# The forward half of a Hartley-domain convolution rebuilt around 64x64 row tiles and VectorE block turns

## The diff under test

Each load now brings pairs of image rows, 1 KB from each of two adjacent channels' row pairs, into one of three buffers in place of two. The first matmul works on 64 rows at a time, in four 64x64 tiles of the array. VectorE transposes its result in 32x32 blocks from PSUM to SBUF in one instruction for half an image, and the second stage runs in four 64x64 tiles too, then VectorE turns its result. The border sums are expanded into functions of the frequencies: those of the columns on VectorE, those of the rows on GpSimd. The coefficients come from eight matmuls in 32x32 tiles, and the taps lie on partitions, so that ScalarE applies them. Images 0 to 5 are smoothed on GpSimd as before; images 6 and 7 go through the channel mixing raw, as two further columns (80 columns in place of 64), and VectorE adds their shares afterwards. The inverse half keeps its matmuls and its stores' sizes; its loops are unrolled. The core of the added code:

```diff
+            by_pair = x.rearrange("n (k g) h w -> n k (g h w)", g=2).rearrange("n k (q e) -> n q k e", e=2 * H)
+
+            def load(n, hs):
+                u = n % RING
+                if n >= RING:
+                    sp.wait_ge(s1_done, (n - RING) * 2 + hs + 1)
+                for m in range(2):
+                    k = slice(8 * m + 4 * hs, 8 * m + 4 * hs + 4)
+                    sp.dma_start(x_ring[:, u, k, :, :].rearrange("q k r w -> q k (r w)"),
+                                 by_pair[n, :, k, :]).then_inc(x_here[u][hs], 16)
+
+            sp.dma_start(k_lt[:, :], lt_in).then_inc(lt_here, 16)
...
+            def stage1(n, hs, r):
+                u = n % RING
+                if r == 0:
+                    pe.wait_ge(x_here[u][hs], 32 * (n // RING) + 32)
+                    if n >= 1:
+                        pe.wait_ge(y_done, 2 * n - 1 + hs)
+                for m in range(2):
+                    for g in range(2):
+                        k = 8 * m + 4 * hs
+                        last = mm(ps[64 * m:64 * m + 64, 2 * hs + g, :], k_lt[64 * g:64 * g + 64, 64 * r:64 * r + 64],
+                                  x_ring[64 * g:64 * g + 64, u, k:k + 4, r, :], start=(r == 0), stop=(r == 1))
+                if r == 1:
+                    last.then_inc(s1_done, 1)
+
+            def stage2(n):
+                u = n % 2
+                if n == 0:
+                    pe.wait_ge(t2_here, 16)
+                pe.wait_ge(y_done, 2 * n + 2)
+                if n >= 1:
+                    pe.wait_ge(d_done, n)
+                    pe.wait_ge(kb_done, n)
+                for s in range(S):
+                    for wb in range(4):
+                        for ipar in range(2):
+                            for m in range(2):
+                                at = 16 * ipar + 8 * s
+                                last = mm(ps[64 * ipar:64 * ipar + 64, B_S2 + m, 128 * s:128 * s + 128],
+                                          k_t2[64 * m:64 * m + 64, wb, s, :],
+                                          y_sb[64 * m:64 * m + 64, u, wb, at:at + 8, :],
+                                          start=(wb == 0), stop=(wb == 3))
+                last.then_inc(s2_done, 1)
+
+            def logits(n):
+                if n == 0:
+                    pe.wait_ge(taps_here, 48)
+                pe.wait_ge(d_done, n + 1)
+                mm(ps[0:NTG, B_S2, LOGIT:LOGIT + 1], conv_sb[:, :], data[0:C, n % 2, 2, 0:1],
+                   start=True, stop=True).then_inc(logit_done, 1)
+
+            def select(n):
+                pe.wait_ge(taps_done, n + 1)
+                mm(ps[:, B_S2 + 1, SELECT:SELECT + C], k_tap[:, O_SEL:], taps_by_c[:, :],
+                   start=True, stop=True).then_inc(sel_done, 1)
+
+            def coefficients(n):
+                if n == 0:
+                    pe.wait_ge(coef_here, 80)
+                pe.wait_ge(kb_done, n + 1)
+                if n >= 1:
+                    pe.wait_ge(terms_done, n)
+                    pe.wait_ge(row_coef_done, n)
+                for cl in range(4):
+                    mm(ps[32 * cl:32 * cl + 32, B_COEF, 0:NINT], kb[32 * cl:32 * cl + NT, :],
+                       k_coef[32 * cl:32 * cl + NT, 0:NINT], start=True, stop=True)
+                for cl in range(4):
+                    r = 32 * (cl ^ 1)
+                    last = mm(ps[32 * cl:32 * cl + 32, B_COEF + 1, 0:NCOL + NROW], kb[r:r + NT, :],
+                              k_coef[r:r + NT, NINT:], start=True, stop=True)
+                last.then_inc(coef_done, 1)
 
             pe.wait_ge(idle_ready, 1)
...
+            for n in range(N):
+                stage1(n, 0, 0)
+                if n >= 2:
+                    coefficients(n - 2)
+                stage1(n, 0, 1)
+                if n >= 1:
+                    stage2(n - 1)
+                stage1(n, 1, 0)
+                if n >= 1:
+                    logits(n - 1)
+                stage1(n, 1, 1)
+                if n >= 1:
+                    select(n - 1)
+            coefficients(N - 2)
+            stage2(N - 1)
             keep_busy(2)
-            stage2(N - 1, 1, 0)
-            filter_logits(N - 1)
-            for quarter in (1, 2, 3):
-                stage2(N - 1, 1, quarter)
+            logits(N - 1)
+            keep_busy(2)
+            select(N - 1)
+            keep_busy(2)
             coefficients(N - 1)
...
+            for hi in range(2):
+                for bh in range(2):
+                    for b in range(5 * bh, 5 * bh + 5):
+                        for q in range(Q):
+                            at = (b % 5) * 8 * NCOLS
+                            grp = (hi * Q + q) * B10 + b
+                            for s in range(S):
+                                last = mm(ps[q * C:(q + 1) * C, B_MIX + 2 * hi + bh, at:at + 8 * NCOLS],
+                                          w_sb[:, s * GRP + grp, :], mixin[:, grp, 1 - s:3 - s, :, :],
+                                          start=(s == 0), stop=(s == 1))
                     last.then_inc(mix_done, 1)
 
             def turn(n):
-
...
+            def spread_taps(n):
+                act.wait_ge(logit_done, n + 1)
+                act.wait_ge(tanh_done, n + 1)
+                nc.scalar.activation(tanh_sb[0:NTG, :], ps[0:NTG, B_S2, LOGIT:LOGIT + 1], ACT.Tanh,
+                                     bias=bn[0:NTG, 1:2], scale=bn[0:NTG, 0:1]).then_inc(tanh_done, 1)
+                act.wait_ge(tanh_done, n + 2)
+                nc.scalar.mul(taps_by_c[:, :], spreads[:, :], tanh_sb[:, 0:1]).then_inc(taps_done, 1)
+
+            def keep_kb(n):
+                act.wait_ge(sel_done, n + 1)
+                nc.scalar.copy(kb[:, :], ps[:, B_S2 + 1, SELECT:SELECT + C]).then_inc(kb_done, 1)
...
+            def turn_rows(n, hs):
+                dve.wait_ge(s1_done, 2 * n + hs + 1)
+                if n >= 2:
+                    dve.wait_ge(s2_done, n - 1)
+                nc.vector.transpose(view(y_sb[:, n % 2, 0, 0, 8 * hs:8 * hs + 1], (1, 8), (KINDS * HC, 4), (HC, 32)),
+                                    view(ps[:, 2 * hs, 0:1], (1, 1024))).then_inc(y_done, 1)
+
+            def turn_columns(n):
+                dve.wait_ge(s2_done, n + 1)
+                if n >= 2:
+                    dve.wait_ge(row_step, 3 * (n - 2) + 1)
+                nc.vector.transpose(data[:, n % 2, :, :].rearrange("p a k -> p (a k)"),
+                                    view(ps[:, B_S2, 0:1], (HC, SLOTS), (512, 2), (1, HC))).then_inc(d_done, 1)
+
+            def products(n):
+                u = n % 2
+                dve.wait_ge(coef_done, n + 1)
+                coef = lambda bank, at, *dims: view(ps[:, B_COEF + bank, at:at + 1], *dims)
+                here = lambda slot, kind, *dims: view(data[:, u, slot, kind:kind + 1], *dims)
+                tt(view(terms[:, u, 0, 0:1], (1, 2), (TERMS * B10, FRQ), (TERMS, B10)),
+                   here(2, 0, (B10, 2), (KINDS, FRQ), (1, B10)), coef(0, 0, (PLANE, 2), (B10, FRQ), (1, B10)), ALU.mult)
+                dve.wait_ge(row_coef_done, n + 1)
+                tt(view(col_prod[:, 0, 0:1], (8 * FRQ, 2), (8, FRQ), (1, 4)), here(2, 20, (0, 2), (KINDS, FRQ), (1, 4)),
+                   coef(1, 0, (8 * FRQ, 2), (8, FRQ), (1, 4)), ALU.mult)
+                tt(view(col_prod[:, 0, 4:5], (8, 2 * FRQ), (2, 2), (1, 2)), here(0, 20, (0, 2 * FRQ), (KINDS, 2), (2, 2)),
+                   coef(1, 4, (8, 2 * FRQ), (2, 2), (1, 2)), ALU.mult).then_inc(col_step, 1)
+                dve.wait_ge(col_step, 2 * n + 1)
+                tr(coef(0, QFN, (1, 2 * FRQ)), col_prod[:, :, :], AX.X, ALU.add).then_inc(col_step, 1)
+                dve.wait_ge(col_step, 2 * n + 2)
+                tt(view(terms[:, u, 0, 2:3], (1, 2), (TERMS * B10, FRQ), (TERMS, B10)),
+                   view(k_basis[:, 0, 0:1], (PLANE, 2), (B10, FRQ), (1, B10)),
+                   coef(0, QFN, (FRQ, 2), (1, FRQ), (0, B10)), ALU.mult).then_inc(terms_done, 1)
+
+            def total(n):
+                dve.wait_ge(terms_done, n + 1)
+                dve.wait_ge(row_done, n + 1)
+                if 2 <= n < BLURRED + 2:
+                    dve.wait_ge(acc_done, n - 1)
+                tr(xht[:, n % 2, :], terms[:, n % 2, :, :], AX.X, ALU.add).then_inc(xht_done, 1)
+
+            def raw(n):
+                i, u = n - BLURRED, n % 2
+                dve.wait_ge(xht_done, n + 1)
+                plus, minus = xht[:, u, 0:GRP], xht[:, u, GRP:]
+                tt(eo_raw[:, i, :, 0], plus, minus, ALU.subtract).then_inc(raw_done, 1)
+                tt(eo_raw[:, i, :, 1], plus, minus, ALU.add).then_inc(raw_done, 1)
+                tt(eo_raw[:, i, :, 2], minus, plus, ALU.subtract).then_inc(raw_done, 1)
+                dve.wait_ge(raw_done, 3 * i + 3)
+                dve.wait_ge(zeroed, 2)
+                for cl in (2, 3):
+                    last = place_raw(nc.vector.tensor_copy, i, cl)
+                last.then_inc(placed_dve, 1)
+
+            turn_rows(0, 0)
```

(281 more changed lines are left out.)

636 lines of the change are left out of this document (249 added, 387 removed).

## What the kernel has to compute

```python
# layer 0: a 3x3 filter whose taps depend on the image's channel means
pooled = x.mean(axis=(2, 3))
lf = tanh(batchnorm(pooled @ conv_w.T)).reshape(N, G, 1, 9, 1)      # G = 8 groups of 4 channels
low = sum over the 9 taps of reflect-padded shifts of x, weighted by lf
x = (low * (inside_all + 1) - inside_all * gap) * lamb_l + x * (lamb_h + 1)
# layer 1: a Hartley transform, 20x20 modes mixed over the channels, and back
x_ht = dht_2d(x)
out_ht[:, :, :20, :20] = compl_mul2d(x_ht[:, :, :20, :20], w1)
y = dht_2d(out_ht) / (H * W)
y = gaussian_smoothing_4d(y)        # also over images and channels, edges repeated, radius 4
return y * mask                     # a mask on the columns
```

## The kernel as it stood

| what | value |
|---|---|
| device time, median of 3 | 187.73 us (186.94 to 189.27) |
| span of the profiled execution | 186.4 us |
| busy TensorE matmul, weight loads, VectorE, ScalarE, GpSimd | 168.5, 104.8, 88.1, 81.4, 39.8 us |
| first forward matmul begins | 12.03 us |
| first mixing matmul begins | 115.61 us |
| 64 to 80 us: busy matmul, VectorE, ScalarE, GpSimd | 15.86, 12.16, 9.58, 4.39 us of 16.00 |
| 16 to 32 us: rate of the transfers | 323 GB/s |
| granted TensorE clock in 64 to 80 us | 1.00 |

### Its profile

One profiled execution on the slowest core, in us unless ns is written; L12 is line 12 of the kernel. 1 busy time (PEld: TensorE's weight loads), 2 busy tenths in 40 slices (PEclk: granted clock), 3 DMA queues, 4 the chain that ended last, 5 costly groups with the idle time before them and its releaser, 6 DMA issues.

```text
span 186.4 us, 4676 instructions
## 1 busy us (share of the span) xinstructions
PE 168.5 (90%) x1906; PEld 104.8 (56%) x1906; DVE 88.1 (47%) x189; ACT 81.4 (44%) x149; POOL 39.8 (21%) x21
## 2 busy tenths in 40 slices
PE   6689999999999999999999995898999999999900
PEld 3124664656656565565658674884775676585400
DVE  0000418438697585975645997102334433433410
ACT  2138794564655646556452117122334334343300
POOL 8993000303508034080420330000000000000000
PEclk9999999999999999999999699999999999999975
DMA  6998999999867636500000000000589998999996
GB/s 173 291 280 265 323 313 337 295 352 292 239 190 225 213 102 199 163 0 0 0 0 2 0 0 0 7 4 4 172 295 317 312 336 293 340 340 313 340 340 230
DMA packets 27509, 36.79 MB, mean 197 GB/s; under 512 B 788, under 2 KB 19388, under 8 KB 27492
## 3 DMA queue, kind: packets, MB, share of 16 engines
q1 hardware_dynamic: 27492, 36.54, 62.3%
HBM read 19.76 MB, written 16.78 MB: 196 GB/s over the span
## 4 chain that ended last, share of the span: by engine, by line
PE 78%; DVE 6%; DMA 5%; ACT 3%; issue 2%; SPq 1%; DVEq 0%
PE ps L374 17%; PE ps L544 16%; PE ps L406 11%; PE ps L384 10%; PE ps L523 7%; PE ps L502 6%; DMA x_ring<-x 5%; PE ps L393 3%; PE ps L394 3%; PE ps L480 3%; ACT mixin L600 2%; DVE xht L798 2%; PE ps L415 2%; PE ps L362 1%; PE ps L427 1%
## 5 line engine op out<-in xcount | busy, mean ns | idle before, releaser
L374 PE MATMUL ps<-x_ring,k_wide 128*64 128x512 f32 x128 | 37.5, 666 | 2.9 <-DMA x_ring<-x 2.9
L612 ACT COPY y_sb<-ps 128x448 f32<-128x448 f32 x32 | 29.6, 930 | 10.4 <-PE ps L384 10.4
L607 ACT COPY freq<-ps 128x512 f32<-128x512 f32 x32 | 18.7, 586 | 31.1 <-PE ps L374 30.6
L544 PE MATMUL ps<-cols,k_wide 128*64 128x330 f32 (+1 forms) x192 | 30.2, 464 | 0.0
L384 PEld LDWEIGHTS ps<-k_wide,freq 128*128 128x128 f32 x128 | 14.0, 145 | 26.5 <-issue 25.4
L406 PEld LDWEIGHTS ps<-k_wide,y_sb 128*128 128x128 f32 x192 | 23.2, 191 | 7.3 <-ACT y_sb L612 4.2
L406 PE MATMUL ps<-k_wide,y_sb 128*128 128x44 f32 x192 | 24.5, 280 | 0.6 <-ACT y_sb L612 0.2
L384 PE MATMUL ps<-k_wide,freq 128*128 128x128 f32 x128 | 21.9, 296 | 0.1
L907 POOL TENSOR_TENSOR spread<-parts,k_wide 128x960 f32<-128x960 f32 (+2 forms) x6 | 10.2, 1692 | 50.2 <-DVE parts L804 50.2
L544 PEld LDWEIGHTS ps<-cols,k_wide 128*64 128x64 f32 x192 | 13.3, 136 | 12.6 <-issue 4.7
L575 ACT COPY rows<-ps 128x330 f32<-128x330 f32 (+1 forms) x24 | 11.1, 462 | 18.2 <-PE ps L544 18.2
(11 more groups left out here) (66 smaller groups left out, 137.8 us busy)
## 6 DMA issues: line engine op xcount, KB each, us to landing
out<-rows SPq DMA_DIRECT2D x16, 640.0 KB, 4.9
out<-rows SPq DMA_DIRECT2D x8, 768.0 KB, 6.7
w_sb<-mix_w SPq DMA_DIRECT2D x2, 960.0 KB, 10.0
x_ring<-x SPq DMA_DIRECT2D x2, 512.0 KB, 5.4
k_wide<-wide SPq DMA_DIRECT2D x1, 533.0 KB, 8.2
x_ring<-x SPq DMA_DIRECT2D x15, 0.5 KB, 8.5
k_wide<-wide SPq DMA_DIRECT2D x1, 225.0 KB, 2.9
k_narrow<-narrow SPq DMA_DIRECT2D x1, 206.2 KB
```

The costliest lines, as they stand in the source:

```text
L374: last = nc.tensor.matmul(ps[half * 64:half * 64 + 64, g % 2, :], const(O_LT, (1, 64)), x_ring[:, u, at:at + G1 // 2 * H], start=True, sto ...
L544: last = nc.tensor.matmul(ps[64 * g:64 * g + 64, B_F[k % 3], 0:nt * NW], const(O_LH + s * H + r * H // 2, (1, H // 2)), cols[:, u, 6 * g:6 ...
L607: nc.scalar.copy(freq[:, g % 2, :], ps[:, g % 2, :]).then_inc(freq_out, 1)
L612: nc.scalar.copy(view(y_sb[:, u, 0, g * G1:g * G1 + 1], (1, G1 // 2), (G1 // 2, 2), (C, NP)), view(ps[:, 2 + g % 2, 0:1], (128, G1 // 2), ...
```

## Forecast, written ahead of the run

TensorE was taken to bound the forward half, the inverse half keeping its matmuls and stores. 187.7 us less 22 for the steps, less 2 at the forward half's end, plus 1 for mixing and shares, gave 165 us, range 155 to 178.

## Timing with the edit

The changed kernel took 175.24 us (median of 4, 174.33 to 177.29) beside 188.5 us for the kernel before (median of 4, 186.94 to 189.75): a ratio of 0.93, 95% interval 0.9213 to 0.9388. Some executions of either kernel are over 1.5% longer than its fastest, and the ratios here leave these out, so a ratio can differ a little from that of the two medians. The profiled execution took 175.69 us with a span of 173.9 us.

| point | before | after | ahead by |
|---|---|---|---|
| third image's first-stage step begins | 29.12 us | 22.95 us | 6.2 us |
| eighth image's step begins | 86.57 us | 68.63 us | 17.9 us |
| eighth image's step ends | 98.03 us | 78.61 us | 19.4 us |
| mixing begins | 115.61 us | 100.58 us | 15.0 us |
| first matmul of the inverse half | 122.19 us | 109.83 us | 12.4 us |

A forecast was written before the change was run, and what follows sets the result against it.

The forecast's parts named there:

- main mechanism: Forward half: TensorE bounds it at 11.4 us per image; transposes and narrow second stage, about 5.7 us of that, go.
- The four tiles: Forward half, TensorE: four 64x64 tiles run at once in the first stage (4.0 us) and second stage (about 2.0 us).
- TensorE's own work: Forward half, per image: stages, coefficients of about 1.1 us and taps of 0.4 us need 7.5 us of TensorE.
- The rival, tiles only two at once: Stages one and two cost 6 us more per image, period 14.7 us, time about 213 us; chance of slower 0.08.
- The step: Forward half, one image's period: 8.7 us, 2.7 us less than before, 22 us over eight images.
- The 1.2 us of waiting: Forward step: waiting added to TensorE's 7.5 us per image, after VectorE beside GpSimd and GpSimd's row borders were named.
- The turns: VectorE, per image: about 3.3 us, estimated from 240 elements of PSUM in 393 ns, beside products and sums.
- The step that failed: End of the forward half: loses part of its serial chain, gains border steps and a GpSimd backlog; 2 us off.
- The wider mixing: Channel mixing, together with VectorE's shares: gives 1 us back.
- The start: Start of the kernel: stays near 12 us.

## Looking back

### Why the forecast was right, and where it was not

The forecast was 165 us, in a range of 155 to 178; 175.24 us was measured, beside 188.5 before. Direction and main mechanism held; the wait within a step had another cause, some sizes were off, and one step went the other way.

**The main cause.** The kernel is faster because TensorE's work in the forward half fell from 11.4 to 7.0 us per image: the transposes through TensorE and the narrow second stage went to VectorE's block turns and to four tiles at a time. With 3.6 us of idle matmuls per step put on TensorE (a step of 10.57 us), everything else of the change in place, the kernel took 186.59 us against 187.06 for the kernel before timed beside it, a ratio of 1.0006. So the rest of the change (larger loads, fewer ScalarE copies, raw images, the longer end of the forward half) brings nothing net while TensorE is nearly as loaded as it was. Of these parts the raw images alone were undone by themselves: then the kernel took 179.53 us, so they keep about 4 us.

**The four tiles.** The forecast took the first stage at 4.0 us, four groups of about 1 us; a group took 1.02 us at full clock, and the new second stage about 1.75 us where 2.0 was forecast. TensorE's own work came to 7.0 us, where 7.5 was forecast. The rival, tiles only two at once, fell with that. The Trainium skill says as much (TensorEngine Tiling (Array Packing), Key Properties: tiles operate independently and can run in parallel); the trace agrees, by the 1.02 us.

**The step.** Forecast 8.7 us; at full clock 8.45 us, over the third to eighth image 9.3 on average. The 1.2 us of waiting was near the 1.42 measured, but that is luck, for its reason was another: the forecast put it on contention with GpSimd and on the row borders. The contention is real in the kernel before (the 40x128 product took 2.15 us beside a GpSimd operation, 0.28 after the last image without one), but VectorE's turns took 1845 to 1945 ns in all sixteen cases, beside GpSimd or not. What paced the step was a loop through both engines, in which TensorE's tap matmul waited for the turn of the second stage, and that turn stood behind the sum of the image before. With those two swapped on VectorE, and no work changed, the step was 7.67 us and the kernel 167.08 us. The turns themselves were sized too small: two of 1.91 and one of 0.71 us are 4.5 us, where 3.3 was estimated; the row behind that estimate (393 ns for 240 elements) gives 4.2 for all three, and 3.4 for the two large ones alone. Of the rate, the Trainium skill (Vector Engine (DVE) Microarchitecture Reference, 3.8 The reshape front-end and per-opcode configuration) says that the block transpose sustains one element per cycle per lane. By its clock of 0.96 GHz (5.2 Measured stream behaviour on trn2, on the same page) 1024 elements would be an estimated 1.07 us; the trace has 1.91 us for 1024 and 0.71 for 512, and the measurement decides.

**Half clock and one clearing.** Not in the forecast at all: the third to fifth step took 9.0, 9.4 and 10.2 us and the eighth 9.9 us. In the fourth, GpSimd cleared an output buffer for 6.9 us ahead of its share of a sum, and TensorE waited 2.40 us. In the others TensorE ran in part at half clock (1.2 of 2.4 GHz; granted clock 0.50 from 41.4 to 46 us, 0.51 from 68.6 to 73.5 us), each time after waits of 1.1 to 2.4 us; other waits of 1.4 us were followed by none. Against 8.45 us each, these four steps cost 4.9 us. With two idle matmuls put into each step's wait, the third to eighth step ran at full clock in the one profile taken, but that kernel took 175.3 us all the same: its first loads came later, and its last second stage and its mixing ran at half clock.

**The step that failed.** The forecast took 2 us off the end of the forward half; it grew by 4.4 us. The words were that it loses part of its serial chain, "the copies for mixing" among it. Those copies grew instead: four on ScalarE of 2.76 us, one after the other, until 98.1 us, though the last sum was done at 91.6. In the kernel before, two engines had shared them, and were done in 4.4 us:

```profile
111.05 4.21 DVE L595 COPY mixin<-acc 32x960 f32<-32x960 f32 x4
111.04 4.42 ACT L600 ACTIVATE mixin<-acc 32x480 f32<-32x480 f32 x4 [7.76 <-DVE acc L831]
```

In the new kernel ScalarE alone moves all 1440 elements of each of the four parts, in 11.1 us, while VectorE idles from 93.4 us on. With three of the four left out, mixing began 8.0 us sooner after the last image's tap matmul and ran at full clock (6.11 us instead of 8.47), and the kernel took 164.51 us (one run), near the forecast. The wider mixing, forecast with VectorE's shares at 1 us more, cost 2.7 us, most of it through that clock: without the three copies it cost 0.3. VectorE's shares lengthened the inverse step, 6.87 us instead of 6.49, yet the inverse half with its stores took as long as before.

**The start.** Forecast unchanged. The first matmul of all began at 7.57 us, against 5.50 before; the 12.03 us in the table ahead of the forecast is the first on the chain of waits, not the first of all. The third image's step began 6.2 us sooner, where two lighter steps at the forecast 2.7 us make 5.4.

In sum: 23 us forecast (22 in the steps, 2 at the end, less 1). In the profiles 19.4 were won by the end of the steps, 4.4 lost at the end and 2.7 in the mixing: about 12.5, 10 us short. The end of the forward half (6.4 us worse than forecast) and the mixing (1.7 us worse), that is, the copies and the half clock behind them, make up the most. The 175.24 us lie near the upper end of the range.

### What to carry to other kernels

When work leaves the engine that sets the pace, add up the engine that receives it as carefully, and put its order of instructions beside the loop of waits: here a swap of two VectorE instructions brought 8 us. Look at the copies between two stages as a chain of their own; here one engine did four in a row while the others were idle, and mixing could have begun 8 us sooner without three of them. An idle pacing engine may cost twice, once for the wait and once for the clock behind it.

### What the runs showed of the hardware

- Less work came with a slower kernel: with three quarters of the transposes of six images left out, a single wait of 1.23 us was followed by about 86 us at half clock (1.2 of 2.4 GHz), with TensorE busy throughout, and 219.05 us in all (one run). In the kernel after, the half-clock stretches of the forward half were over in 3 to 7 us. Why one lasted and the others did not was not found.
- A 32x32 block turn from PSUM took 1.91 us for 128x1024 and 0.71 us for 128x512, so 1.9 and 1.4 ns per element; the larger one writes at a stride of 16 elements. Whether the stride is why wasn't tried.
- A ScalarE copy of 32x1440 that writes every fourth element took 2.76 us, 1.9 ns per element; a plain 128x512 copy from PSUM in the kernel before took 0.59 us, 1.1 ns per element. Here too the stride was not tried by itself.
- In the kernel before, a VectorE product of two small SBUF tiles (40x128) that began at 70.20 us, during a GpSimd addition of 128x960, took 2.15 us and ended within 0.2 us of it; the same product took 0.28 us after the last image, with GpSimd idle.
